# Mamba-2 layer with FFN: the next slot's decays ahead of the gated y on ScalarE, and the product with C ahead of the low part of y on VectorE

**Profiler page.** How to read it: one execution, slowest core, us unless ns; L and a number is a source line. 1 busy time by engine, 2 the same in 40 slices (tenths; PEclk the granted TensorE clock), 3 DMA queues, 4 the chain that set the end, 5 groups by cost and what they waited for, 6 DMA issues and landing times.

```text
span 1802.7 us, 32028 instructions
## 1 busy us (share of the span) xinstructions
PE 1650.2 (92%) x9812; PEld 1283.2 (71%) x9812; DVE 1455.0 (81%) x2055; ACT 1143.6 (63%) x2255; POOL 1057.3 (59%) x1039
## 2 busy tenths in 40 slices
PE   5989999899998999998998999989999999999778
PEld 4767777676776767676776777767677776767566
DVE  6678797888978788796888878787887879889686
ACT  3565848567485765757566584856758476674742
POOL 2365665656656655665666566665666656666442
PEclk9999999999999999999999999999999999999989
DMA  3742332323232333324323232232323223233220
GB/s 110 164 148 90 120 100 96 112 90 126 100 113 90 110 111 99 127 77 146 120 96 129 83 128 92 97 124 79 129 100 120 88 98 116 95 125 100 82 83 35
DMA packets 104710, 191.48 MB, mean 106 GB/s; under 512 B 28496, under 2 KB 31696, under 8 KB 104016
## 3 DMA queue, kind: packets, MB, share of 16 engines
q1 hardware_dynamic: 104528, 189.26, 32.3%
HBM read 183.45 MB, written 5.77 MB: 105 GB/s over the span
## 4 chain that ended last, share of the span: by engine, by line
DVE 35%; issue 27%; ACT 20%; PE 9%; POOL 6%; DMA 1%; DVEq 1%; ACTq 1%; SPq 0%; POOLq 0%
DVE xs L969 6%; PE proj_ps L402 5%; ACT seg L678 4%; DVE olo L1023 4%; DVE xs L996 4%; DVE state L1004 4%; ACT cdec L666 4%; DVE seg L1066 3%; DVE xs L991 3%; DVE xdt L1042 3%; DVE bc L969 2%; ACT ysq L659 2%; PE out_ps L402 2%; ACT whi L603 2%; POOL wlo L750 2%
## 5 line engine op out<-in xcount | busy, mean ns | idle before, releaser
L750 POOL TENSOR_TENSOR wlo<-wraw,whi 128x512 fp32r<-128x512 f32 x288 | 367.1, 1296 | 441.5 <-ACT whi L603 441.5
L402 PE MATMUL proj_ps<-hThi,whi 128*128 128x512 f32 x1152 | 468.3, 407 | 52.4 <-POOL wlo L750 42.3
L402 PE MATMUL proj_ps<-hThi,wlo 128*128 128x512 f32 x1152 | 452.4, 393 | 0.0
L402 PE MATMUL proj_ps<-hTlo,whi 128*128 128x512 f32 x1152 | 451.7, 392 | 0.0
L657 ACT ACTIVATE yhi<-xs 128x512 fp32r<-128x512 f32 x128 | 80.3, 627 | 560.0 <-DVE xs L996 560.0
L678 ACT ACTIVATE seg<-seg,dtcs 128x128 f32<-128x128 f32 x1024 | 312.1, 389 | 20.7 <-POOL seg L782 20.7
L969 DVE SCALAR_TENSOR_TENSOR xs<-proj_ps,par,xs 128x511 f32<-128x511 f32 (+2 forms) x384 | 286.4, 746 | 17.3 <-ACT xs L629 8.2
L402 PEld LDWEIGHTS proj_ps<-hThi,whi 128*128 128x128 f32 x1152 | 218.0, 189 | 115.2 <-ACT gate L635 25.0
L402 PEld LDWEIGHTS proj_ps<-hThi,wlo 128*128 128x128 f32 x1152 | 217.6, 189 | 47.8
L402 PEld LDWEIGHTS proj_ps<-hTlo,whi 128*128 128x128 f32 x1152 | 218.3, 189 | 41.6 <-issue 0.2
L402 PE MATMUL out_ps<-ohi,yhi 128*128 128x512 f32 x512 | 228.9, 447 | 2.8 <-DVE ylo L1018 2.8
(11 more groups left out here) (149 smaller groups left out, 2893.5 us busy)
## 6 DMA issues: line engine op xcount, KB each, us to landing
wraw<-in_w SPq DMA_DIRECT2D x288, 256.0 KB, 2.8
csb<-cs_scratch SPq DMA_DIRECT2D x128, 512.0 KB, 4.1
oraw<-in_ow SPq DMA_DIRECT2D x128, 256.0 KB, 2.7
acc<-in_x SPq DMA_DIRECT2D x2, 1024.0 KB, 6.7
out<-acc SPq DMA_DIRECT2D x8, 256.0 KB, 2.0
hT_scratch<-ohi SPq DMA_DIRECT2D x1, 1024.0 KB, 5.0
hT_scratch<-olo SPq DMA_DIRECT2D x1, 1024.0 KB, 7.0
dtcs_scratch<-gate SPq DMA_DIRECT2D x16, 64.0 KB, 3.5
```

The lines of the kernel that those rows point to most:

```text
L402: last = pe.matmul(out, a(kt), m(kt), start=start and kt == 0 and i == 0, stop=stop and kt == n_k - 1 and i == 2)
L750: pool.tensor_tensor(wlo[:, j % RING], wraw[:, j % RING], whi[:, j % RING].bitcast(F32), ALU.subtract).then_inc(w_lo, 1)
```

**Starting point.**

| what | value |
|---|---|
| median of 3 runs | 1806.9 us |
| the profiled execution's own time / its span | 1804.84 / 1802.7 us |
| PE (TensorE) busy | 1650.2 us, 92% |
| DVE (VectorE) busy | 1455.0 us, 81% |
| ACT (ScalarE) busy | 1143.6 us, 63% |
| POOL (GpSimd) busy | 1057.3 us, 59% |
| granted clock, whole span | 0.986 |

**Reference program.**

```
x = x + mixer(layernorm(x));  x = x + (layernorm(x) @ sign) * softplus(scale)

mixer: gate, xBC, dt = split(h @ in_proj_w.T);  x, B, C = split(silu(causal_conv4(xBC) + conv_b))
dt = clip(softplus(dt + dt_bias), 0.001, 100);  cs = cumsum(dt * A) inside a chunk
Lmat = where(tril, exp(cs[l] - cs[s]), 0)                            # "seg" in the kernel
Ydiag  = einsum((C B^T) * Lmat, x * dt)
states = einsum(B, exp(cs[-1] - cs), x * dt)                         # "dend", "xdtd"
carry  = carry * exp(cs[-1]) + states                                # "cend", "state"
Yoff   = einsum(C * exp(cs), carry)                                  # "cdec"
y = (Ydiag + Yoff + x * D) * silu(gate)
out = (y * rsqrt(mean_group(y^2) + eps) * norm_w) @ out_proj_w.T
```

**Patch.** In slots 1 to 6 ScalarE issues `chunk_decays` and `decays` of the next slot first, ahead of `gated` of the slot before; in slots 0 and 7 the order stays. On VectorE `end_decay` goes ahead of `finish_y`, and `times_c` goes from behind `y_low` (and `add_out`, `split_o`) to ahead of it, in all slots that have it. No instruction is added or removed.

```diff
@@ ScalarE, slot(sl) @@
+                decays_first = 0 < sl.k < SLOTS - 1
+                if sl.next and decays_first:
+                    chunk_decays(sl.at(1))
+                    decays(sl.at(1))
                 if sl.prev:
                     gated(sl.at(-1))
-                if sl.next:
+                if sl.next and not decays_first:
                     chunk_decays(sl.at(1))
                 feed_forward(sl, None, turn, None)
...
                 if early:
                     leave_projection(sl, now[0])
-                if sl.next:
+                if sl.next and not decays_first:
                     decays(sl.at(1))
@@ VectorE, slot(sl) @@
                 leave = leave_gate if sl.k >= X_SILU_SLOT else convolve
+                if sl.next and leaves(sl.at(1)):
+                    end_decay(sl.at(1))
                 if sl.prev:
                     finish_y(sl.at(-1))
-                if sl.next and leaves(sl.at(1)):
-                    end_decay(sl.at(1))
+                if sl.next and reads(sl.at(1)):
+                    times_c(sl.at(1))
                 if sl.prev:
                     y_low(sl.at(-1))
...
                 if sl.next:
-                    if reads(sl.at(1)):
-                        times_c(sl.at(1))
                     times_dt(sl.at(1))
```

**Forecast.** It took TensorE to bound the middle of the kernel; closing most of its 3.6 us of holes in slots 2 to 7, about 3.3 us a step, makes 53 us over sixteen steps, hence 1754 us, range 1728 to 1786.

**After the run.** The changed kernel takes 1699.24 us (median of 4 runs, 1697.16 to 1701.98) against 1807.64 us before (median of 4 runs).

What follows compares the result with a forecast made beforehand.

Steps and rivals of the forecast that it cites:

- TensorE bounds the middle of the kernel: Mid-kernel, TensorE is the limit, with small holes per eight-slot step: 3.6 us in slots 2 to 7, 3.5 in 0 and 1.
- Nothing certain in slots 0 and 1: TensorE's 3.5 us of holes in slots 0 and 1 were counted as no sure gain in the sum.
- the closing of all holes of its step: TensorE's holes in all eight slots closed, 7.1 us a step over sixteen steps: 113 us.
- the exponentials fit in front of the gated y: On ScalarE, idle 6.79 us before the gated y; GpSimd's mask was ready at 910.3 us, the gated y taken at 912.85.
- the product with C fills the wait for yhi: On VectorE, filling 137.8 us in 114 waits, so the product with dt comes about 1 us earlier.
- Weights 2 to 3 us earlier: ScalarE's weight split, and GpSimd's low half behind it, should come 2 to 3 us earlier.
- Slot 6, with the long activation about 2 us sooner: In slot 6 the long activation of x, behind which slot 7's weights wait, also comes 2 to 3 us earlier.
- No work is added: Whole kernel: the change was said to add no work; no size given.
- The feared case: Late mask makes yhi and ylo wait behind the exponentials: 2.4 us a step, 38 us in all, 1845 us; slower 0.06.

**Why the prediction was wrong.**

The main cause: in slots 1 to 5 of every step VectorE, and not TensorE, set the pace, and the change took 8.8 us out of VectorE's path in the step looked at, until TensorE's own work filled the step. Of the 8.8 us, 5.0 were idle time of VectorE, mostly waits for yhi (the high part of the gated y, 2.6 us) and for the exponential of cdec (the decays that multiply C, 1.5 us), and 3.8 were VectorE instructions that had been stretched beside GpSimd. In slots 6, 7 and 0 TensorE catches up and needs 1.3 us more, so the step fell from 106.83 to 99.34 us, and TensorE is busy for all of the 99.34; over 15 steps the mean fell from 106.4 to 99.7 us. With the waits closed and nearly all of the stretches left (the exponentials of seg, the decays inside a chunk, in their old place) the kernel took 1711.3 us; with the waits left and the stretches mostly removed (three of GpSimd's operations cut to 2 columns in slots 1 to 5 of the kernel before, which makes GpSimd's own work shorter too) it took 1734.2 us; before it took 1806.7 us and after 1699.2 us. The two parts, 95 and 72 us alone, come to more than the 107 us of both, since TensorE's own work ends the gain: the step looked at takes 100.6 us with the waits closed and 99.3 with both.

Point by point:

- "TensorE bounds the middle of the kernel": this step failed. TensorE's 92% was read as the bound and its holes as the whole stake. The chain of work that ended last said otherwise on the page of before: VectorE 35%, ScalarE 20%, TensorE 9%. After the change it reads 78% for TensorE. What the runs show in its place is VectorE at the pace in slots 1 to 5: there TensorE's holes came to 2.8 us of 66.65, and the stretch became 8.8 us shorter. The Trainium skill, on the page "Perfetto Trace Analysis", section "Identifying the Most-Contended Engine", says that matmul busy time is a poor measure of how near TensorE is to its limit, and takes its share of peak arithmetic and its weight loads' busy share instead. By the weight loads' share the profile of before has TensorE at 71% and VectorE at 81%, and the trace agrees: VectorE set the pace in slots 1 to 5. After the change the shares are 76% and 83%, while TensorE has no hole in the step looked at, so the share alone would mislead there; the chain does not.

- Nothing certain in slots 0 and 1, so 3.3 us a step and 53 us in all: this term of the sum was mis-sized, as 6.7 us a step came over 15 steps. Slot 1 is one of the changed slots, but TensorE's 3.5 us of holes in slots 0 and 1 were left out. With the decays put back behind the gated y in slot 1 alone the kernel took 1743.3 us, 44 us more than the changed one. The prediction had priced the closing of all holes of its step at 113 us, and 108 came, but that they lie so near is in part luck: over the span TensorE's idle time fell by 78.7 us, and 23.8 us came off its busy time, which the prediction held fixed. The holes of an engine that does not set the pace need not close in the slots where they show.

- That the exponentials fit in front of the gated y, and that the product with C fills the wait for yhi: right. VectorE's wait for yhi fell from 137.8 to 51.1 us, and of its 35 us of waits for cdec's exponential none is left. TensorE's wait for the product with dt fell from 53.9 to 2.4 us. Both halves of the change are needed for the whole gain. With ScalarE's order put back alone it took 1890.8 us, 84 us slower than before, since the product with C then stood 208 us in wait for its exponential. With the product with C put back alone it took 1748.2 us, 59 us faster than before.

- Weights 2 to 3 us earlier as a second source of gain: mostly wrong. With the exponentials of seg back in front of the weight split it took 1711.3 us, so this part is worth about 12 us, and in that run VectorE's stretches were back too (60.03 us busy against 56.97), so how much of the 12 is the weights' is not shown. TensorE's wait for the low half of the weights, 42.3 us before, was 19.7 us in that run, although the weight split stood where it had stood before: most of it followed from the lag of VectorE and ScalarE.

- Slot 6, with the long activation about 2 us sooner: worth nothing that can be measured. With the old order in slot 6 the kernel took 1701.8 us (ratio to before 0.9423, interval 0.9403 to 0.9443, against 0.9403 with 0.9390 to 0.9416). TensorE had no hole in slots 6, 7 and 0 of the step looked at in either.

- "No work is added" was right but missed that work would shrink: VectorE's instructions took 44.6 us less. The long ones could be seen in the trace of before: the state's decay, a product of two tensors in SBUF, took 1.61 us at most, 1.22 as a median and 0.67 at least.

- The feared case, that GpSimd's mask comes late and yhi waits behind the exponentials, did appear, in small: yhi and the squares share ScalarE's queue, and TensorE waited 15.1 us for the sum of squares, which it did not before.

What stays open: how the 3.8 us of stretches divide between the order on ScalarE and that on VectorE. With the product with C put back they stayed away for the most part (VectorE busy for 57.45 us in slots 1 to 5), and with seg's exponentials in their old place they came back (60.03 us), which points to the place of seg's exponentials and of what GpSimd does behind them. No run moved one GpSimd instruction alone. Why three of 15 steps still took over 103 us after the change is open as well.

**What to carry to other kernels.**

Ask first which engine the chain of waits runs through in the stretch, and take the stake from that engine's waits and its stretched instructions there, down to the next engine's busy time; the holes of a busier-looking engine can be only its lag, as here. When VectorE and GpSimd share a stretch, compare the least and the median duration of VectorE's instructions that read two tensors of SBUF: the difference is time that another order may win. Price each half of a reorder over two engines by itself: here VectorE's half alone cost 84 us, ScalarE's half alone won 59, and both won 108.

**What the runs showed of the hardware that was not expected.**

VectorE stands still beside GpSimd until GpSimd's operation has ended. In the kernel before, the product of two SBUF tensors of 128 x 512 took 673 to 1612 ns, and the same size with one operand in PSUM 686 to 690 ns over 64 instances. With VectorE's new order and ScalarE's old one the same product took 682 ns as a median and 744 at most: there no instance started with more than 0.3 us of a GpSimd operation left. The product with C, 1.22 us as a median in the changed kernel, reached 2.37 us when it was put back behind the low part of y with ScalarE's new order kept, with a median of 1.53 us:

```profile
L1056 DVE TENSOR_TENSOR cdec<-cdec,bc x96: 1214/1528/2367, 117.0 to 1715.3; 128x1024 f32<-128x1024 f32 x96
```

Its place alone does not do it: in the kernel before, in the same place, its median was 1.23 us and its most 2.06.

The Trainium skill, on the page "SBUF — State Buffer", section "SBUF: two separate sides", describes the pair of ports that VectorE and GpSimd share as "an exclusive lock, not a bandwidth split", taken by a VectorE instruction with two SBUF inputs only against a GpSimd operation that reads SBUF. This case's trace agrees: a decay of 0.67 us that started 0.05 us behind a GpSimd mask of 1.11 us took 1.60 us, near the rest of the mask and its own length (1.06 + 0.67 = 1.73), though a little less.

TensorE's clock can fall behind a short hole, and here that cost no time. In the run with slot 1 in the old order, TensorE stood idle for 1.85 us until 940.24 us, and the clock then fell (stretches of 1 us of that run: length, busy time of TensorE, of its weight loads, of VectorE, ScalarE and GpSimd, then the granted clock, DMA share and GB/s):

```profile
939.00:940.00 1.00, 0.00 (x0) 0.00 (x0) 1.00 (x2) 1.00 (x5) 0.00 (x0) 1.00 0.00 0
940.00:941.00 1.00, 0.76 (x2) 0.69 (x3) 1.00 (x3) 1.00 (x4) 0.00 (x0) 0.64 0.00 0
941.00:942.00 1.00, 1.00 (x3) 0.76 (x3) 1.00 (x3) 1.00 (x4) 0.00 (x0) 0.50 0.14 35
942.00:943.00 1.00, 1.00 (x4) 0.75 (x3) 0.96 (x4) 0.93 (x2) 0.99 (x1) 0.50 0.94 305
943.00:944.00 1.00, 1.00 (x5) 0.79 (x4) 0.96 (x2) 0.64 (x1) 1.00 (x2) 0.66 0.96 305
944.00:945.00 1.00, 1.00 (x6) 0.82 (x5) 1.00 (x2) 0.91 (x3) 1.00 (x2) 1.00 0.75 188
```

0.50 is the lower level, 1.2 GHz, and 1.00 is 2.4 GHz. Matmuls followed each other every 0.43 us in place of 0.23. A hole of 1.58 us in slot 4 of the kernel before left the clock at 1.00. But the step with the fall took 101.25 us, and an earlier step of the same run without one 101.17:

```profile
932.80:1034.05 101.25, 98.68 (x598) 78.14 (x597) 85.45 (x122) 71.79 (x139) 62.99 (x65) 0.98 0.34 111
417.64:518.81 101.17, 98.04 (x601) 77.40 (x601) 85.37 (x123) 71.76 (x139) 63.08 (x65) 1.00 0.34 111
```

VectorE set the pace there: slots 1 to 5 took 60.93 us in both steps. Over the whole span the clock was 0.961 with ScalarE's order put back, 0.975 with the product with C put back, and 0.986 before and after the change.
